# The clip's upper bounds made by GpSimd in place of the vector engine

### What does this kernel compute?

```python
scores = jnp.einsum('bhnd,bhjcd->bhnjc', q, kc) / jnp.sqrt(jnp.asarray(Dh, dtype=q.dtype))
scores = jnp.clip(scores, -10.0, 10.0)
mask = adj_matrix.reshape(N, Nc, CHUNK)[None, None]
scores = jnp.where(mask == 0, jnp.asarray(-10.0, scores.dtype), scores)
attn = jax.nn.softmax(scores, axis=-1)
ctx = jnp.einsum('bhnjc,bhjcd->bhnd', attn, vc)
...
```

### What does the change do?

The function that makes the upper bounds moves from the vector engine's program to GpSimd's, with a wait for the unit clips that read the buffer two steps earlier. The first is made ahead of the units, and each later one in the second unit of the step before, ahead of that unit's subtraction.

```diff
--- before.py
+++ after.py
@@ -532,6 +532,15 @@
                 nc.gpsimd.tensor_tensor(probs_lo[:, k % LOWS, :, :], probs[:, k % PROBS, :, :], probs_hi[:, k % PROBS, :, :],
                                         ALU.subtract).then_inc(s_lo_p, 1)
 
+            def make_clip(s):
+
+                g, c = divmod(s, NC)
+                pool.wait_ge(s_edge, s + 1)
+                if s >= 2:
+                    pool.wait_ge(s_cl, H * (s - 1))
+                nc.gpsimd.tensor_scalar(clip_hi[:, s % 2, :, :], edge[:, 2 * c:2 * c + 2, g * GROUP:(g + 1) * GROUP],
+                                        2 * CLIP, -CLIP, ALU.mult, ALU.add).then_inc(s_ch, 1)
+
             def add_to_x(g, row, i):
 
                 two = slice(2 * i, 2 * i + 2)
@@ -569,8 +578,11 @@
                 nc.gpsimd.memset(wh[:, GT * g:GT * g + GT, :, D:DV].rearrange("p t h d -> p (t h) d"),
                                  1.0).then_inc(s_wh1, 1)
 
+            make_clip(0)
             for k in range(UNITS):
                 g, u = divmod(k, PER_G)
+                if k % H == 1 and k // H + 1 < STEPS:
+                    make_clip(k // H + 1)
                 if not low_by_vector(k):
                     low0(k)
                 if u in (30, 31) and g < NG - 1:
@@ -1117,13 +1129,6 @@
                 dve.wait_ge(s_bias, 1)
                 nc.vector.tensor_tensor(beta_all[:, :], beta_all[:, :], bias_all[:, :],
                                         ALU.subtract).then_inc(s_diff, 1)
-
-            def make_clip(s):
-
-                g, c = divmod(s, NC)
-                dve.wait_ge(s_edge, s + 1)
-                nc.vector.tensor_scalar(clip_hi[:, s % 2, :, :], edge[:, 2 * c:2 * c + 2, g * GROUP:(g + 1) * GROUP],
-                                        2 * CLIP, -CLIP, ALU.mult, ALU.add).then_inc(s_ch, 1)
 
             def make_wa(part):
 
@@ -1422,7 +1427,6 @@
                         norm_step(i, GT, s_ln3)
 
             make_edge(0)
-            make_clip(0)
             dve.wait_ge(s_b, 3 * DMA)
             for job in FIRST_JOBS:
                 low(job)
@@ -1440,8 +1444,6 @@
                 beside0(k, 2)
                 if k % H == 1 and s < STEPS:
                     make_edge(s)
-                if k % H == 2 and s < STEPS:
-                    make_clip(s)
                 if ENDED_AT.get(k - 1) in PROJECTIONS:
                     low(ENDED_AT[k - 1])
                 if 19 <= k < 23:
```

### Where does the old version spend its time?

How to read it: one execution, slowest core, us unless ns; L and a number is a source line. 1 busy time by engine, 2 the same in 40 slices (tenths; PEclk the granted TensorE clock), 3 DMA queues, 4 the chain that set the end, 5 groups by cost and what they waited for, 6 DMA issues and landing times.

```text
span 663.5 us, 21637 instructions; the slowest of 8 cores (654.3 to 663.5 us)
## 1 busy us (share of the span) xinstructions
PE 541.1 (82%) x9166; PEld 439.7 (66%) x9166; DVE 552.7 (83%) x1056; ACT 452.4 (68%) x907; POOL 320.6 (48%) x201
## 2 busy tenths in 40 slices
PE   4769999899787798787897775669867978997991
PEld 3547777577564476564675545559767977997991
DVE  1538798787999989999989996593899999996976
ACT  1348666776576796676985767433977766996692
POOL 0336554666677776696766784520563552000000
PEclk9888888888788999999999988897998988997997
DMA  5771312320222321032411001400010241211012
GB/s 160 173 215 49 97 51 79 76 87 34 65 65 66 96 84 48 33 97 66 118 44 37 31 3 32 65 10 26 2 56 13 36 128 35 34 18 20 3 35 95
DMA packets 32192, 41.14 MB, mean 62 GB/s; under 512 B 2592, under 2 KB 20704, under 8 KB 32096
## 3 DMA queue, kind: packets, MB, share of 16 engines
q1 hardware_dynamic: 32096, 39.76, 22.6%
HBM read 29.23 MB, written 4.23 MB: 50 GB/s over the span
## 4 chain that ended last, share of the span: by engine, by line
PE 35%; DVE 29%; ACT 14%; issue 13%; DMA 5%; SPq 3%; DVEq 0%; ACTq 0%
PE ps L823 8%; PE ps L776 8%; PE ps L757 7%; DVE room L1294 6%; DVE room L1349 6%; ACT room L908 4%; ACT room L990 4%; PE ps L828 3%; ACT ps L942 3%; PE ps L658 2%; PE ps L700 2%; DVE room L1319 2%; DMA adj_in<-adjT 2%; DVE square L1183 2%; DVE rstd L1186 2%
## 5 line engine op out<-in xcount | busy, mean ns | idle before, releaser
L532 POOL TENSOR_TENSOR room<-room 128x1024 f16<-128x1024 f32 x112 | 218.0, 1950 | 149.0 <-ACT room L908 147.0
L908 ACT ACTIVATE room<-room,consts 128x1024 f32<-128x1024 f32 x128 | 148.0, 1156 | 93.8 <-DVE room L1294 93.4
L823 PE MATMUL ps<-room 128*128 128x130 bf16 (+3 forms) x2048 | 175.0, 216 | 33.8 <-DVE room L1349 20.2
L776 PEld LDWEIGHTS ps<-room 128*128 128x128 bf16 (+1 forms) x4096 | 146.1, 101 | 83.5 <-issue 62.6
L776 PE MATMUL ps<-room 128*128 128x65 bf16 (+1 forms) x4096 | 153.2, 199 | 48.6 <-DVE room L1319 48.4
L990 ACT ACTIVATE room<-adj_in,b_step 128x1024 bf16<-128x1024 f32 (+1 forms) x144 | 141.8, 1043 | 41.3 <-DVE room L1349 35.9
L1294 DVE SCALAR_TENSOR_TENSOR room<-ps,clip_hi 128x1024 f32<-128x1024 f32 x128 | 154.9, 1210 | 13.9 <-PE ps L757 13.4
L823 PEld LDWEIGHTS ps<-room 128*128 128x128 bf16 x2048 | 133.0, 100 | 38.4 <-DVE room L1349 25.3
L757 PE MATMUL ps<-room 128*128 128x512 f16 x512 | 144.8, 410 | 11.8 <-DVE room L1294 6.3
L828 PE MATMUL ps<-room,edge 128*128 128x65 bf16 x1376 | 130.2, 198 | 0.0
L1349 DVE TENSOR_TENSOR room<-room,edge 128x1024 bf16<-128x1024 bf16 (+1 forms) x144 | 105.4, 761 | 19.1 <-ACT room L990 11.2
(11 more groups left out here) (128 smaller groups left out, 536.8 us busy)
## 6 DMA issues: line engine op xcount, KB each, us to landing
adj_in<-adjT SPq DMA_DIRECT2D x32, 512.0 KB, 3.9
room<-room SPq DMA_DIRECT2D x32, 128.0 KB, 2.4
adj_in<-a_scratch SPq DMA_DIRECT2D x8, 512.0 KB, 8.2
xt_wh<-xT SPq DMA_DIRECT2D x4, 512.0 KB, 8.2
room<-room SPq DMA_DIRECT2D x32, 64.0 KB, 2.1
xk<-x SPq DMA_DIRECT2D x4, 512.0 KB, 8.4
x_scratch<-xk SPq DMA_DIRECT2D x4, 512.0 KB, 3.6
xt_wh<-x_scratch SPq DMA_DIRECT2D x1, 2048.0 KB, 9.5
```

The costliest lines, as they stand in the source:

```text
L532: nc.gpsimd.tensor_tensor(probs_lo[:, k % LOWS, :, :], probs[:, k % PROBS, :, :], probs_hi[:, k % PROBS, :, :], ALU.subtract).then_inc(s_l ...
L776: last = nc.tensor.matmul(ps[:, 4 + k % 2, t * DV:t * DV + width], p[:, slot, j, t * P:t * P + P], v[:, c, h, j, :], start=(j == 0 and t = ...
L823: last = nc.tensor.matmul(o[:, 0:DX if both else DV], g_bufs[:, m % 4, tok], w[:, h, jt, 0:DX if both else DV], start=first, stop=False, s ...
L908: nc.scalar.activation(probs[:, k % PROBS, :, :], probs[:, k % PROBS, :, :], ACT.Exp, scale=0.125, bias=consts[:, 0:1]).then_inc(s_e0, 1)
```

### How fast was the old version?

| | before |
|---|---|
| time, median of 3 (lowest to highest) | 664.19 us (663.68 to 671.34) |
| span of the profiled execution, slowest core | 663.5 us |
| busy: TensorE matmul, vector, ScalarE, GpSimd | 541.1, 552.7, 452.4, 320.6 us |
| vector instructions, GpSimd instructions | 1056, 201 |
| chain that ended last: TensorE, vector, ScalarE, issue | 35%, 29%, 14%, 13% of the span |

### What was predicted before the run?

In the first layer waits alternate between the nearly full vector engine and TensorE, vector time being worth about half. 22 us less 4 us is 18 us, of which 7 us reach the end: 657 us, range 648 to 666.

### Faster or slower?

Slower: a run takes 0.7% more time than it did.

With the bounds on GpSimd the kernel takes 666.99 us (median of 20 runs, 661.54 to 684.6) against 663.04 us before (20 runs, 655.47 to 671.34). The ratio is 1.007, with a 95% interval of 1.0039 to 1.0101.

What follows compares the result with a forecast made beforehand.

Steps and rivals of the forecast that it cites:

- What the relief is worth: First layer: 22 us off the vector engine less 4 us given back is 18 us, of which 7 us reach the end.
- What GpSimd's work gives back: Small vector instructions that meet a GpSimd instruction end with it; more frequent meetings cost 3 to 5 us of vector time.
- A delay on GpSimd should reach nobody: Bounds are wanted about 9 us after their start, subtraction results about four units later; a 2 us GpSimd delay holds up nobody.
- The rival of 670 us: Meetings on nearly every edge and norm step add over 22 us to vector chain; GpSimd's delay reaches context products; no own chance.
- Partly returned where the edges are made while GpSimd waits: At the making of the edges, part of the 3 to 5 us given back returns, as GpSimd waits; no own size.
- GpSimd's duration: A bound of 1024 elements on GpSimd takes 1.8 us, 58 us in all, fitting into 149 us of idle time.

### Why was the prediction wrong?

It said 657 us (648 to 666) and the kernel took 666.99 us, slower than before instead of faster. The main cause is that the bounds on GpSimd, with their waits, cost more than the vector engine's relief is worth. With the bounds made by no engine the kernel took 657.0 us against 664.4 us of the kernel before, a gain of 7.3 us. With them on GpSimd it lost 4.0 us, so GpSimd's share is some 11 us.

**What the relief is worth: right in the number, by two errors that cancel.** The prediction counted 22 us of relief, less 4 us given back, and let 7 us of these 18 us reach the end. With the bounds made by no engine, 7.3 us did. But the vector engine's busy time fell there by 12.1 us (552.7 to 540.6), not by 22: part of the 22.3 us was time in which the bounds were stretched, and that moved to other instructions (the edges went from 31.0 to 34.9 us). Each microsecond that was really freed was worth 0.6 us, not 0.4 us. That the two errors cancel is luck.

**What GpSimd's work gives back: the step that failed.** The prediction named a right mechanism, that small vector instructions which meet a GpSimd instruction end only with it, but put it at 4 us of vector time, which is less than 2 us at its own rate of 7 us for 18. Between the kernel without bounds and the kernel with the bounds on GpSimd, the vector engine's busy time grew by 6.9 us (540.6 to 547.5) and the time by some 11 us. Most of that vector time lies in the four-column layer-norm steps: 53.9 us before, 56.2 us with the bounds left out, 63.8 us after. In one norm two of them took 1.45 and 1.82 us instead of 0.13 and 0.17 us, each ending with a GpSimd subtraction. A few of them run between two unit clips, each on the result of the one before, so their length can delay the next clip. How much of it stays is not fixed. In this norm the clip behind them came 2.8 us late, and the next was level again, because before the change another step of the norm had met a subtraction.

**"A delay on GpSimd should reach nobody": wrong, and no term of the sum stood for it.** GpSimd's two new waits alone, with no new work and the bounds still on the vector engine, lengthened the third of the four groups of units (units 64 to 96 of 128) from 92.3 to 94.1 us, and on cores of the same granted clock the whole kernel by some 5 us (648.7 to 653.5). The vector engine was busy 1.9 us longer in the group with the same instructions. With the change, it also waits in that group 1.1 us for GpSimd's residual sum, on all eight cores and on none before. TensorE's context products did not come to wait for the late subtractions; its weight loads waited for them 4.1 us in the group before, 2.3 to 3.1 us after on six cores, and 5.6 to 5.7 us on the two cores whose group was longest.

**The rival of 670 us came near in time, but not by its path.** It wanted more than 22 us added to the vector engine's chain, and the context products waiting for GpSimd. The vector engine's busy time fell by 5.2 us, and on six of the eight cores the context products waited no longer for GpSimd than before.

**Which instructions pay.** Over the whole trace after the change, the product of two 128x4 tiles in SBUF took 123 ns at its shortest and 2091 ns at its longest, where it ended with a GpSimd subtraction. The add of 128x256 with one input in PSUM stayed between 407 and 426 ns, the statistics with one SBUF input between 390 and 428 ns, and the unit clip with its scores in PSUM between 1182 and 1226 ns, all beside the same GpSimd work. The Trainium skill says the same (page "SBUF — State Buffer", section "Who interferes with whom"): a vector instruction with two SBUF inputs, or a `tensor_scalar` in a two-port mode, and a GpSimd instruction that reads SBUF hold a shared port pair one at a time, and "the other fully blocks". By that rule the trace agrees, with 2091 ns against 123 ns.

**"Partly returned where the edges are made while GpSimd waits": borne out.** The edges took 33.7 to 34.9 us on the eight cores with the bounds left out, and 30.8 to 31.9 us with them on GpSimd, 3 us less. That GpSimd's waiting is the reason was not tested by itself.

**GpSimd's duration: too long.** The estimate was 1.8 us for a bound, 58 us in all; it took 1.05 us and 33.6 us. Even so small an addition was enough.

**What stays open.** The cost is not a fixed price for each instruction. With only the bounds near the norms on the vector engine the third group took 92.5 us, with only those on GpSimd 92.4 us, and with all on GpSimd 93.8 us. Nearness explains the first norm in these (19.97 us with the nearby bounds on the vector engine, 20.8 to 20.9 us with them on GpSimd) but not the second. In the fourth group the norm steps were stretched nearly as much as in the third, from 13.5 to 17.2 us, and the group took 90.6 us before and 90.4 us after. So the stretching is shown, and that GpSimd's share costs more than the relief; how one turns into the other is shown only in places. Which meeting takes place depends on the phase between the two engines, and no run here says how to place all 32 bounds without loss. The time of the whole kernel also has parts that the units don't show: from the start of the last unit clip to the end it took 249 to 259 us on the cores before (406.1 to 655.2 us on core 3, 404.3 to 663.5 us on core 7), a spread wider than the change's effect. On cores of the same granted clock the change costs 2 to 3 us (648.7 to 651.2), less than the 4.0 us of the medians.

### What carries over to other kernels?

Work that is taken off a busy vector engine and given to GpSimd can be paid for again there: in this kernel with the vector instructions that read two SBUF tiles (or scale one from SBUF) and now find GpSimd running, and with the later start of what GpSimd does next. Before moving it, list the short vector instructions of that kind which depend on one another, look on the timeline whether they run in GpSimd's gaps, and ask whether those gaps survive. To bound the gain, leave the work out on both engines first: here that showed a gain of 7 us where 22 us of instructions were to go, and a vector engine that was busy only 12 us less. And put GpSimd's new waits in without the work: here they alone cost some 5 us.

### What did the runs show that was not expected?

The granted TensorE clock differs between pairs of cores in one execution. From 75 to 135 us, after the change, core 4 and core 7 (columns as in the windows above; the clock is the third number from the end):

```profile
75.00:135.00 60.00, 56.51 (x737) 41.48 (x734) 50.66 (x83) 40.97 (x103) 37.64 (x24) 0.81 0.29 75
```

```profile
75.00:135.00 60.00, 52.80 (x847) 39.52 (x846) 53.72 (x90) 45.08 (x116) 43.78 (x27) 1.00 0.28 79
```

Core 7 is at the upper of the clock's two levels, 2.4 GHz; core 4 is granted 0.81 of it, which is neither level. Cores 4 and 5 spent some 160 us so and ended at 664.9 and 663.5 us; the other six ended between 646.4 and 656.6 us. In the profiled execution of before all eight cores had such a stretch. A slowest core is therefore compared with a core that had the same clock, or, better, in a stretch where both are at full clock.
